# Layer A's value product as three products of rounded parts, with the order of steps computed anew

## What was changed

Layer A's `vv` uses `split_product` as layer B's does, on `xt_h`/`xt_l`, which are now made for layer A too. The rounded weights `v_a_high` lie in the place that layer B's value weights are later loaded to, so that load waits for layer A's `vv`; the rests `v_a_low` overwrite the weights they are taken from. The whole table `SHIFT` is replaced, and with it the order of steps of every engine.

```diff
+            ready += {"vb": [("vv", A, t, KC - 1) for t in (EARLY, LATE)]}.get(LATER_PARTS[n][0], [])
...
-            if l == B:
-                add("xt_high", (l, t), "ACT", 0.54, [("xt_copy", l, t)])
-                add("xt_low", (l, t), "POOL", 1.35, [("xt_high", l, t)])
+            add("xt_high", (l, t), "ACT", 0.54, [("xt_copy", l, t)])
+            add("xt_low", (l, t), "POOL", 1.35, [("xt_high", l, t)])
...
-                first = [("xt_copy", l, t), ("in", "wv", 0)] if l == A else [("xt_low", l, t)]
-                add("vv", (l, t, c), "PE", 1.06 if l == A else 0.92, (first if c == 0 else [("vv", l, t, c - 1)]) + ([("w_low", "v_b", c)] if l == B else []),
+                first = [("xt_low", l, t)]
+                add("vv", (l, t, c), "PE", 0.88, (first if c == 0 else [("vv", l, t, c - 1)]) + [("w_low", V_OF[l], c)],
...
-SPLIT = {"wo_a": ("in", "wo", A), "base": ("load", LOAD_OF["wb"]), "v_b": ("load", LOAD_OF["vb"])}
-HIGH = {"wo_a": "w_high", "base": "late_high", "v_b": "late_high"}
+SPLIT = {"v_a": ("in", "wv", 0), "wo_a": ("in", "wo", A), "base": ("load", LOAD_OF["wb"]), "v_b": ("load", LOAD_OF["vb"])}
+V_OF = ("v_a", "v_b")
+HIGH = {"v_a": "w_high", "wo_a": "w_high", "base": "late_high", "v_b": "late_high"}
...
-        parts = {"wo_a": (rounded("wo_a_high", [P, KC, D], "w_qkv", K * KC * D), rounded("wo_a_low", [P, KC, D], "w_out")),
+        parts = {"v_a": (rounded("v_a_high", [P, KC, D], "w_qkv", (3 + 2) * KC * D), rounded("v_a_low", [P, KC, D], "w_qkv", 2 * KC * D)),
+                 "wo_a": (rounded("wo_a_high", [P, KC, D], "w_qkv", K * KC * D), rounded("wo_a_low", [P, KC, D], "w_out")),
...
+                    if (name, c) == ("vb", 0):
+                        for t in (EARLY, LATE):
+                            sp.wait_ge(*done("vv", A, t))
...
             def vv(l, t, c):
                 if c == 0:
-                    if l == A:
-                        pe.wait_ge(*done("xt_copy", l, t))
-                        pe.wait_ge(w_in[(A, 2)], 16)
-                    else:
-                        pe.wait_ge(*done("xt_low", l, t))
+                    pe.wait_ge(*done("xt_low", l, t))
                     wait_bank_free(pe, ("vv", l, t))
-                if l == A:
-                    token_product(("vv", l, t), xt[:, t], w_qkv[:, A, 2], c)
-                    return
-                pe.wait_ge(*done("w_low", "v_b", c))
-                split_product(("vv", l, t), xt_h[:, t], xt_l[:, t], "v_b", c)
+                pe.wait_ge(*done("w_low", V_OF[l], c))
+                split_product(("vv", l, t), xt_h[:, t], xt_l[:, t], V_OF[l], c)
...
             def w_high(name, c):
 
-                act.wait_ge(wo_in, 16)
-                for t in (EARLY, LATE):
-                    act.wait_ge(*done("qk", A, t, K))
+                if name == "v_a":
+                    act.wait_ge(w_in[(A, 2)], 16)
+                else:
+                    act.wait_ge(wo_in, 16)
+                    for t in (EARLY, LATE):
+                        act.wait_ge(*done("qk", A, t, K))
```

More of the change, by code:

```diff
@@ L132, in work @@
         for c in range(KC):
-            free = {"wo_a": [("qk", A, LATE, K, KC - 1)], "v_b": [("vv", A, LATE, KC - 1)], "base": [("qk", A, LATE, Q, KC - 1)]}[name]
+            free = {"wo_a": [("qk", A, LATE, K, KC - 1)], "v_b": [("vv", A, LATE, KC - 1)], "base": [("qk", A, LATE, Q, KC - 1)]}.get(name, [])
             add(HIGH[name], (name, c), *(("ACT", 0.53) if HIGH[name] == "w_high" else ("DVE", 0.37)), [("load", LOAD_OF["wb"] - KC + 1 + c) if name == "base" else ("load", LOAD_OF["vb"] - KC + 1 + c) if name == "v_b" else came] + free)
@@ L287 @@
 OF_K_OR_Q = ("qk_bias", "qk", "qk_out", "qk_power", "qk_norm", "turn", "lift", "piece_high", "piece_rest", "piece_mid", "piece_low", "spread")
[L289 to L296, removed]
[3 rows of a table removed]
[L300 to L325, removed]
[4 rows of a table removed]
-         ('xt_copy', 0, 1): 8.5, ('xt_copy', 1, 0): -86.5, ('xt_copy', 1, 1): -7.5, ('xt_high', 1, 0): 29.6, ('xt_high', 1, 1): 118.7, ('xt_low',
-         1, 0): 23.9, ('xt_low', 1, 1): -3.4}
@@ new lines @@
+SHIFT = {('at', 0, 1): -68.8, ('at', 1, 1): -58.3, ('at_copy', 0, 0): -54.1, ('at_copy', 0, 1): 28.0, ('at_copy', 1, 1): -33.2, ('at_low', 0, 0):
+         -14.9, ('at_low', 0, 1): 17.8, ('bias_pieces',): -28.8, ('exp', 0, 0): -22.6, ('exp', 0, 1): -83.5, ('exp', 1, 0): 13.3, ('exp', 1, 1):
+         -9.4, ('ffn', 0, 0): 111.7, ('ffn', 0, 1): -59.5, ('ffn', 1, 1): 94.5, ('ffn_low', 0, 1): 70.2, ('ffn_low', 1, 1): 19.7, ('ffn_out', 0,
+         0): 122.9, ('ffn_out', 0, 1): -39.9, ('ffn_out', 1, 1): -38.7, ('ffn_rest', 0, 0): 23.8, ('ffn_rest', 0, 1): -106.7, ('ffn_rest', 1, 1):
+         -66.1, ('h', 0, 0): -71.4, ('h', 1, 1): -0.4, ('hwt', 0, 0): -0.7, ('hwt', 0, 1): -32.9, ('hwt', 1, 1): 7.6, ('hwt_copy', 0, 0): 39.2,
+         ('hwt_copy', 1, 1): -18.5, ('in',): 23.0, ('late_high', 'base', 0): 54.0, ('late_high', 'base', 1): 17.6, ('late_high', 'base', 2):
+         -7.6, ('late_high', 'base', 3): 71.5, ('late_high', 'v_b', 1): 26.7, ('late_high', 'v_b', 2): -68.4, ('late_high', 'v_b', 3): -52.8,
+         ('lift', 0, 0, 0): -113.8, ('lift', 0, 0, 1): -43.7, ('lift', 0, 1, 0): -2.5, ('lift', 0, 1, 1): -22.0, ('ln1_norm', 0, 0): -3.2,
[3 rows of a table added]
+         ('o_copy', 0, 0): -59.3, ('o_copy', 1, 0): -27.0, ('o_copy', 1, 1): 0.2, ('o_norm', 0, 0): -31.4, ('o_norm', 0, 1): 21.2, ('o_norm', 1,
+         1): -41.7, ('o_turn', 0, 0): -23.1, ('o_turn', 0, 1): 122.2, ('o_turn', 1, 1): 7.0, ('peak_copy', 0, 0): -11.5, ('peak_copy', 0, 1):
+         -63.3, ('peak_copy', 1, 0): -7.9, ('peak_copy', 1, 1): 123.6, ('peak_pieces', 0, 1): 72.0, ('peak_pieces', 1, 0): -73.9, ('peak_pieces',
+         1, 1): -1.8, ('peak_send', 0, 0): -62.4, ('peak_send', 0, 1): 12.0, ('peak_send', 1, 0): 1.1, ('peak_send', 1, 1): -134.5, ('peak_turn',
+         0, 0): -88.1, ('peak_turn', 0, 1): 12.1, ('peak_turn', 1, 0): 0.9, ('piece_high', 0, 0, 0): -52.1, ('piece_high', 0, 0, 1): 4.5,
+         ('piece_high', 0, 1, 0): -1.1, ('piece_high', 1, 0, 0): -33.3, ('piece_high', 1, 1, 0): 29.8, ('piece_high', 1, 1, 1): 22.0,
+         ('piece_low', 0, 0, 0): 68.2, ('piece_low', 0, 0, 1): -24.7, ('piece_low', 0, 1, 0): 120.7, ('piece_low', 0, 1, 1): -81.6, ('piece_low',
+         1, 0, 0): -14.8, ('piece_low', 1, 1, 0): -21.5, ('piece_low', 1, 1, 1): -25.2, ('piece_mid', 0, 0, 0): -42.9, ('piece_mid', 0, 1, 0):
+         78.2, ('piece_mid', 0, 1, 1): -93.0, ('piece_mid', 1, 0, 0): 25.1, ('piece_mid', 1, 1, 0): 3.1, ('piece_mid', 1, 1, 1): -52.5,
+         ('piece_rest', 0, 0, 0): -10.2, ('piece_rest', 0, 0, 1): -195.1, ('piece_rest', 0, 1, 0): -4.4, ('piece_rest', 1, 0, 0): -6.9,
+         ('piece_rest', 1, 1, 0): 4.1, ('piece_rest', 1, 1, 1): -154.6, ('pv', 0, 0): 227.7, ('pv', 0, 1): 499.7, ('pv', 1, 0): 25.2, ('pv', 1,
+         1): 6.3, ('qk', 0, 0, 0): -0.7, ('qk', 0, 0, 1): 30.1, ('qk', 0, 1, 0): 115.8, ('qk', 0, 1, 1): 40.6, ('qk', 1, 0, 0): -64.7, ('qk', 1,
+         1, 0): -5.4, ('qk', 1, 1, 1): -57.1, ('qk_bias', 1, 0, 0): 55.4, ('qk_bias', 1, 1, 0): 5.5, ('qk_norm', 0, 0, 0): 94.2, ('qk_norm', 0,
+         0, 1): -2.3, ('qk_norm', 0, 1, 0): 42.9, ('qk_norm', 0, 1, 1): 103.7, ('qk_out', 0, 0, 0): 120.3, ('qk_out', 0, 0, 1): 0.2, ('qk_out',
+         0, 1, 0): -15.7, ('qk_out', 0, 1, 1): -3.1, ('qk_power', 0, 0, 0): 41.0, ('qk_power', 0, 0, 1): -26.2, ('qk_power', 0, 1, 0): -47.2,
+         ('qk_power', 0, 1, 1): -128.1, ('route_exp', 0, 0): 88.6, ('route_exp', 0, 1): -67.4, ('route_exp', 1, 1): -17.7, ('route_max', 0, 0):
+         19.5, ('route_max', 0, 1): -0.1, ('route_rank', 0, 1): 27.4, ('route_rank', 1, 1): 36.4, ('route_weight', 0, 0): -30.7, ('route_weight',
+         0, 1): -10.2, ('route_weight', 1, 1): -3.4, ('s', 0, 0): 51.1, ('s', 0, 1): -28.8, ('s', 1, 0): 4.8, ('s', 1, 1): 0.5, ('s_max', 0, 1):
+         67.8, ('s_max', 1, 0): -5.6, ('s_max', 1, 1): -14.2, ('spread', 0, 0, 0): -107.3, ('spread', 0, 0, 1): -35.9, ('spread', 0, 1, 0): -9.9,
+         ('spread', 0, 1, 1): 0.9, ('spread', 1, 0, 0): 1.0, ('spread', 1, 1, 0): -36.5, ('spread', 1, 1, 1): 5.7, ('st', 0, 0): -144.0, ('st',
+         0, 1): 162.0, ('st', 1, 0): 4.1, ('st', 1, 1): -82.1, ('turn', 0, 0, 1): -48.1, ('turn', 0, 1, 0): 13.6, ('turn', 0, 1, 1): 5.4,
+         ('v_out', 0, 0): 53.6, ('v_out', 0, 1): 33.8, ('v_out', 1, 1): -26.8, ('vv', 0, 0): 33.5, ('vv', 0, 1): 9.4, ('vv', 1, 0): 2.8,
+         ('w_high', 'v_a', 0): 162.3, ('w_high', 'v_a', 1): 71.6, ('w_high', 'v_a', 2): -1.7, ('w_high', 'v_a', 3): -158.0, ('w_high', 'wo_a',
+         0): -28.4, ('w_high', 'wo_a', 1): -4.7, ('w_high', 'wo_a', 2): 96.0, ('w_high', 'wo_a', 3): -20.8, ('w_low', 'base', 0): 4.5, ('w_low',
+         'base', 1): 3.6, ('w_low', 'base', 2): -48.6, ('w_low', 'base', 3): -8.4, ('w_low', 'v_a', 0): 138.0, ('w_low', 'v_a', 1): -6.1,
```

(9 more changed lines are left out.)

## What the kernel has to compute

```python
x = hidden_states                                    # (4, 256, 512)
x = x + attn_a(layernorm(x))                         # layer A, 32 heads of 16
x = x + ffn(layernorm(x))                            # base product + routed low-rank part
x = x + attn_b(layernorm(x))                         # layer B, causal, with biases
x = x + ffn(layernorm(x))

def attn_a(x):
    qkv = clip(einsum('bsd,ed->bse', x, Wqkv), -8, 8)   # 512 -> 3 * 512
    q, k, v = split(qkv, 3)
    q, k = layer_norm(q), layer_norm(k)
    scores = q k' / 4 + slopes * rel, causal
    return (softmax(scores) v) Wout'
```

## The kernel as it stood

| | before |
|---|---|
| time, median of 2 runs (lowest to highest) | 150.32 us (148.48 to 152.16) |
| profiled execution, its own time | 149.2 us |
| its span, slowest core (core 6) | 147.4 us |
| spans of the 8 cores | 135.2, 137.1, 146.2, 144.6, 135.7, 136.7, 147.4, 146.2 us |
| granted clock of the same cores | 1.000, 0.988, 0.854, 0.855, 1.000, 0.997, 0.828, 0.827 |
| PE busy, core 6 | 138.9 us (94%) |
| DVE, ACT, POOL busy | 84.3, 57.0, 45.9 us |
| line 737, the plain float32 products | 25.2 us in 48 records |
| chain that ended last | PE 80%, DMA 8%, ACT 3%, SP's queue 3% |

### Its profile

One profiled execution on the slowest core, in us unless ns is written; L12 is line 12 of the kernel. 1 busy time (PEld: TensorE's weight loads), 2 busy tenths in 40 slices (PEclk: granted clock), 3 DMA queues, 4 the chain that ended last, 5 costly groups with the idle time before them and its releaser, 6 DMA issues.

```text
span 147.4 us, 3214 instructions; the slowest of 8 cores (135.2 to 147.4 us)
## 1 busy us (share of the span) xinstructions
PE 138.9 (94%) x1200; PEld 95.8 (65%) x1200; DVE 84.3 (57%) x186; ACT 57.0 (39%) x134; POOL 45.9 (31%) x104
## 2 busy tenths in 40 slices
PE   6799999999896999999999899989999999999992
PEld 2344454445464686778988587979976667886681
DVE  4614648987987877546273785551256870234542
ACT  3030077971135461783852224143111258730310
POOL 2300202790527738764400422330005350000400
PEclk9998888888888888888888888888888888888888
DMA  4898966777446342445575434043762000000002
GB/s 125 196 337 258 325 247 162 200 207 203 115 102 222 66 132 92 148 144 147 104 201 164 111 107 122 8 120 100 202 164 59 9 3 6 4 2 0 4 0 71
DMA packets 12478, 18.38 MB, mean 125 GB/s; under 512 B 2047, under 2 KB 8071, under 8 KB 12039
## 3 DMA queue, kind: packets, MB, share of 16 engines
q1 hardware_dynamic: 12462, 18.17, 43.3%
HBM read 12.32 MB, written 0.26 MB: 85 GB/s over the span
## 4 chain that ended last, share of the span: by engine, by line
PE 80%; DMA 8%; ACT 3%; SPq 3%; DVE 2%; issue 1%; POOL 1%; DVEq 0%
PE ps_pool L737 14%; PE ps_pool L746 9%; PE ps_pool L781 9%; PE ps_pool L851 7%; PE ps_pool L728 7%; PE ps_pool L875 7%; PE ps_pool L818 5%; PE ps_pool L854 4%; DMA w_gate<-wgate 3%; PE ps_pool L905 3%; PE ps_pool L955 3%; PE ps_pool L935 3%; SPq L663 2%; DMA x<-tokens 2%; DMA qt_a<-nmt 2%; PE ps_pool L973 2%
## 5 line engine op out<-in xcount | busy, mean ns | idle before, releaser
L1254 DVE TENSOR_REDUCE pm<-ps_pool 128x2 f32<-128x512 f32 (+1 forms) x36 | 23.4, 686 | 6.3 <-PE ps_pool L823 3.1
L737 PE MATMUL ps_pool<-w_qkv,xt 128*128 128x512 f32 x48 | 25.2, 679 | 0.0
L1078 ACT ACTIVATE pt<-ps_pool 128x512 f32<-128x512 f32 x36 | 20.2, 597 | 12.1 <-PE ps_pool L854 7.3
L737 PEld LDWEIGHTS ps_pool<-w_qkv,xt 128*128 128x128 f32 x48 | 9.9, 215 | 10.9 <-issue 10.2
L781 PEld LDWEIGHTS ps_pool<-xt,w_qkv 128*128 128x128 f32 x96 | 13.2, 223 | 1.7 <-issue 1.6
L781 PE MATMUL ps_pool<-xt,w_qkv 128*128 128x128 f32 x96 | 13.4, 308 | 0.6 <-ACT xt L997 0.6
L854 PE MATMUL ps_pool<-masks 128*128 128x256 bf16 (+1 forms) x36 | 12.5, 347 | 0.0
L875 PE MATMUL ps_pool<-pt,v 128*17 128x128 f32 (+1 forms) x384 | 12.0, 272 | 0.0
L851 PE MATMUL ps_pool<-qt_a,kt_a 112*128 112x128 bf16 x96 | 10.3, 239 | 1.2 <-DMA qt_a<-nmt 1.2
L1149 POOL CAST nms<-pm 128x8 bf16<-128x8 f32 (+1 forms) x16 | 3.1, 195 | 25.2 <-DVE pm L1254 24.3
L818 PE MATMUL ps_pool<-kt_a,qt_a 112*128 112x128 bf16 (+1 forms) x64 | 10.2, 272 | 0.1
(11 more groups left out here) (134 smaller groups left out, 265.1 us busy)
## 6 DMA issues: line engine op xcount, KB each, us to landing
w_qkv<-wqkv SPq DMA_DIRECT2D x12, 256.0 KB, 3.5
w_qkv<-wqkv SPq DMA_DIRECT2D x2, 1024.0 KB, 11.2
kt_a<-pieces_t SPq DMA_DIRECT2D x12, 128.0 KB, 2.4
qt_a<-pieces_t SPq DMA_DIRECT2D x12, 128.0 KB, 2.4
kt_b<-pieces_t SPq DMA_DIRECT2D x12, 128.0 KB, 2.4
w_qkv<-wk_first SPq DMA_DIRECT2D x4, 256.0 KB, 6.4
w_out<-wout SPq DMA_DIRECT2D x1, 1024.0 KB, 14.4
w_base<-wbase SPq DMA_DIRECT2D x4, 256.0 KB, 3.5
```

The lines of the kernel that those rows point to most:

```text
L737: ins = pe.matmul(bank(*unit), a[:, c, :], w[:, c, :], start=c == 0, stop=c == KC - 1)
L1078: nc.scalar.activation(pt[:, k % PT_RING, :], bank("st", l, t, n), ACT.Exp, scale=HD ** -0.5).then_inc(S["exp"], 1)
L1254: nc.vector.tensor_reduce(pm[:, unit_no[(l, t)], columns * n:columns * (n + 1)], bank("s", l, t, n).rearrange("p (j k) -> p j k", j=column ...
```

## On the chip

New time over old: 1.036, so slower.

The changed kernel took 154.3 us (median of 13 runs, 152.66 to 155.87) against 149.9 us for the kernel before (10 runs, 148.48 to 152.16); the medians are 4.4 us apart. It is slower: its fastest run is above the slowest of the kernel before. Fast runs alone, in which no die ran slower than the other at a lower clock, give a ratio of 1.036 (95% interval 1.023 to 1.050), from only two of the 13. The profiled execution took 152.66 us, with a longest span of 150.9 us.

A forecast was written before the change was run, and what follows sets the result against it. TensorE was taken to bound the stage of layer A's products. Its saving of 2.1 us, less 0.5 us for VectorE slowed beside GpSimd and gaps, gave -1.6 us of 150.3: 148.7 us, range 146.2 to 151.0 us.

The forecast's parts named there:

- TensorE's saving of 2.1 us: Layer A's value product: eight plain float32 chunks of 1.05 us become split chunks of 0.79 us, ridding TensorE of 2.1 us.
- The 0.5 us for GpSimd beside VectorE: Chain making Q's pieces: GpSimd's added rests slow VectorE; 0.5 us of the gain taken for this and gaps it opens.
- The rival: Before the scores: value-weight rests land Q's pieces 3 us or more later, TensorE idles, about 153.5 us; slower by over 2%: 0.10.
- The new order neither wins nor loses more than some tenths: Order of steps: should change the time by some tenths at most, as TensorE idled only 0.84 us from 35 to 45 us.

## Review

### Why the prediction was wrong

Its direction was wrong: it forecast 148.7 us, a gain of 1.6, and the kernel became 4.4 us slower. The main cause is the rests that the change put on GpSimd: about 2 us. They run beside the VectorE operations that make Q's pieces, these stretch to about twice their length and more, and the scores begin late. Four such rests put alone into the kernel before, in its own order, made cores of equal clock 1.9 to 2.5 us longer; with the four cut short in the changed kernel, cores of equal clock became 1.4 to 2.2 us shorter, of the 3.1 us (low clock, no dips) to 4.0 us (full clock) by which it exceeded the kernel before. They are not the whole: with them and the rests of the wo weights cut short the kernel still took 152.2 us. What is left comes with stretches of half clock, which the kernel before hardly has; what brings them was not isolated. (A core at full clock that goes to 0.81 for the rest of the run is called a fallen core here, and a stretch of some 3 us at about half clock a dip.)

**TensorE's saving of 2.1 us.** The size was right: twelve records of the split product take 3.15 us at the low clock, as forecast, where four plain chunks took 4.2. The step that failed is that all of it was counted as time of the kernel, because TensorE was fully busy there, although the prediction itself says that Q's pieces, not TensorE, decide when the scores can begin. TensorE was busy with work that did not hold up the scores. What the scores wait for is the chain of Q: normalise, turn, scale, cut, spread by DMA. With the plain product put back into the changed kernel, the scores of a full-clock core began as soon after the first product as with the split one (27.0 and 27.1 us), TensorE idled 1.2 us less before them, and the median span rose by 0.5 us (by 1.0 between cores with one dip each) instead of the 1.4 that eight plain chunks cost at that clock. Only with the rests of the value and the wo weights cut short, and so no operation of VectorE stretched, did the scores of fallen cores begin 1.0 to 1.6 us sooner than before. Full occupation of an engine does not show that it sets the pace; when its work shrank, a gap of 1.81 us opened before the scores.

**The 0.5 us for GpSimd beside VectorE.** This term was mis-sized, about 2 us by the runs above, though its row was read: a normalisation of 0.55 us that took 1.51. In the kernel before, two operations were stretched so, by 2.0 us in all (1.51 for 0.55, 1.71 for 0.69). In the changed kernel there are seven, 5.0 us in all (1.79 for 0.69, 0.83 for 0.69, 1.49 for 0.55, 3.45 for 1.38, 1.16 for 0.69, 0.98 for 0.69). The forecast took one stretch, not how many chain operations the new rests would meet, nor that they push the four wo rests, which used to end at 33.0 us, to 31.0 to 37.5 us and onto the cuts. Nor did it count GpSimd's own queue: the power for the late Q tile, ready to run at 28.4 us and 0.55 us long alone, stood behind three rests and ended at 29.8 us. The Trainium skill says in "SBUF — State Buffer", under "Who interferes with whom", that a VectorE instruction with two inputs in SBUF contends with a GpSimd instruction that reads SBUF, that a `tensor_scalar` in a two-port mode contends with GpSimd too, and that there the one issued later is blocked for the whole of the other. The trace agrees on which operations stretch: the cut with two SBUF inputs took 1.7 us instead of 0.69, the `tensor_scalar` of the normalisation 1.49 instead of 0.55, and the copy of `v` from PSUM kept its 0.68 us beside the same rests.

**The rival.** The strongest counter-case, Q's pieces 3 us late, TensorE idle before the scores, 153.5 us, is near what came: the scores of a fallen core began 1.5 us late counted from its first product, TensorE stood for 1.81 us, and the time was 154.3 us. That the two times agree so closely is partly luck, as the delay was half of what it named and the dips, which it did not name, have a part in the time. The chance of 0.10 given to slower was too small. The range's upper end, 151.0, was 3.3 us too low.

**The new order neither wins nor loses more than some tenths.** This stays open in part. With the rests of the value and the wo weights cut short, the late tile's scores began no sooner than before, although the early tile's began 1.0 to 1.6 us sooner. Cores without dips were then 0.9 us longer than before at full clock (135.9 against 135.0) and equal at the low clock (146.9 us both, on one chip), but 28 of 40 fallen cores had dips, and the time was 152.2 us. That is left for the changed order and the added roundings; which of them was not separated, except that the two token roundings and their rests, added alone to the kernel before, made cores of equal clock no longer (146.2 against 146.4 us) and gave none of them a dip. The tables could not be exchanged to find out: either one on the other's steps gave about 159 us.

**A step that was missing: the clock.** The forecast took the granted clock as given. Of the 34 fallen cores seen of the kernel before, none had a mean clock under 0.824; of 124 of the changed kernel, 99 did, and those are longer: 150.5 us (median) at means of 0.817 to 0.823 and 153.2 us below that, against 149.5 us above. In the traced core the clock goes to about half from 38.3 to 41.7 us, 1.2 us after TensorE's gap before the scores. So a gap can be paid for twice. It need not be: of the ten fallen cores in the two traces of the changed kernel all have the gap and seven a dip soon behind it. With the stretched chain and the dips together the slowest cores come to 150.3 to 152.5 us on the chip where those of before came to 146.5 to 147.6 in six of its seven executions. What one dip costs is not settled: between two cores of one execution it came to about 1.7 us, and in the profiled execution the two fallen cores with a dip spanned 149.9 and 150.6 us, the two without 149.6 and 150.9.

### What to carry to other kernels

Before moving arithmetic to GpSimd, list the VectorE operations that will run in the same microseconds and read from SBUF, and price each at its stretched length; also look at what small GpSimd steps of the chain stand behind the new ones in its queue. A saving on a busy engine counts only as far as the next stage waits for that engine: follow the inputs of the next stage (here the DMAs of Q's pieces) instead of the busy share. And a gap on TensorE can cost more than itself, when the clock dips behind it.

### What the runs showed of the hardware

- The low clock comes to pairs of cores: in every execution of the table above cores 0 and 1, 2 and 3, 4 and 5, 6 and 7 stand or fall together, and the traced ones fall to 0.81 and do not come back to full clock. The kernel before had no fallen core among 56 on one chip, 20 of 56 on another and 14 of 56 on a third.
- Some work of ScalarE and GpSimd beside TensorE at 8 to 11 us came with 38 of 40 cores fallen, against 20 of 56 of the kernel before beside it. That it is the added load that does it is an inference; the counts are what was measured.
- A fallen core costs about 11 us of 135 here (146.4 against 135.1 us), more than the change itself.
- GpSimd's rests are stretched less by VectorE than VectorE by them: 1.27 us alone, 1.63 on average in the group of four beside the cuts, where the cuts went from 0.69 to 1.73 us.
